# Layer 1 attention: a new order of the operations in a pipeline step on three engines

**Profile.** One profiled execution on the slowest core, in us unless ns is written; L12 is line 12 of the kernel. 1 busy time (PEld: TensorE's weight loads), 2 busy tenths in 40 slices (PEclk: granted clock), 3 DMA queues, 4 the chain that ended last, 5 costly groups with the idle time before them and its releaser, 6 DMA issues.

```text
span 397.6 us, 8109 instructions
## 1 busy us (share of the span) xinstructions
PE 339.7 (85%) x2511; PEld 251.2 (63%) x2516; DVE 257.6 (65%) x750; ACT 238.0 (60%) x837; POOL 151.0 (38%) x253
## 2 busy tenths in 40 slices
PE   2899899799799758899999999999999999726332
PEld 2487476477467446678787787777877777514022
DVE  2657537836855674555775857677585867645966
ACT  2545946746755732876767767667676675426370
POOL 3032141341332211453654636556463454414004
PEclk9999979979978968999999999999999999966955
DMA  7820000000000010000000000000000000000003
GB/s 199 214 66 0 21 2 1 21 0 0 0 0 0 0 54 0 2 0 2 3 2 2 1 2 3 2 1 2 2 2 2 0 2 3 0 2 0 0 0 106
DMA packets 12482, 7.13 MB, mean 18 GB/s; under 512 B 3808, under 2 KB 12000, under 8 KB 12448
## 3 DMA queue, kind: packets, MB, share of 16 engines
q1 hardware_dynamic: 11728, 6.51, 6.3%
q10 hardware_dynamic: 720, 0.20, 0.2%
HBM read 5.66 MB, written 1.05 MB: 17 GB/s over the span
## 4 chain that ended last, share of the span: by engine, by line
PE 64%; DVE 18%; issue 5%; POOL 4%; ACT 4%; DMA 2%; SPq 1%; DVEq 1%; POOLq 0%; ACTq 0%
PE psum L858 13%; PE psum L966 9%; PE psum L1152 9%; PE psum L862 7%; PE psum L1166 7%; PE psum L864 4%; PE psum L863 4%; PE psum L996 2%; DVE work L1371 2%; POOL rstd L480 2%; PE psum L1053 2%; DVE st L1362 2%; DVE hgm L1624 2%; DMA KT<-in_L_xattn_Wkv 2%; DVE KT L1621 2%
## 5 line engine op out<-in xcount | busy, mean ns | idle before, releaser
L801 ACT ACTIVATE work<-psum,nmx 128x129 f32<-128x129 f32 x256 | 84.6, 389 | 9.4 <-DVE nmx L1518 9.4
L858 PE MATMUL psum<-ident,work 128*128 128x128 f32 (+2 forms) x416 | 69.8, 296 | 13.9 <-DVE work L1371 4.5
L1512 DVE COPY work<-psum 128x512 f32<-128x512 f32 x64 | 43.9, 686 | 50.3 <-PE psum L858 49.6
L858 PEld LDWEIGHTS psum<-ident,work 128*128 128x128 f32 (+2 forms) x416 | 48.1, 149 | 32.1 <-issue 15.5
L560 POOL TENSOR_TENSOR work<-work,rden 128x512 f32<-128x512 f32 x64 | 67.9, 1061 | 0.0
L862 PE MATMUL psum<-split 128*128 128x256 f32 (+2 forms) x128 | 58.3, 455 | 0.0
L801 ACT ACTIVATION_READ_ACCUMULATOR work<-psum,nmx 128x1 f32 x256 | 51.1, 200 | 0.0
L792 ACT ACTIVATE work<-psum 128x256 f32<-128x256 f32 x56 | 21.5, 384 | 44.4 <-PE psum L864 44.4
L966 PE MATMUL psum<-KT,work 64*128 64x129 f32 x512 | 45.8, 298 | 2.0 <-DVE den L1528 1.3
L1518 DVE TENSOR_REDUCE nmx<-psum 128x4 f32<-128x516 f32 x64 | 44.3, 692 | 3.4 <-PE psum L966 3.4
L864 PE MATMUL psum<-split 128*128 128x256 f32 (+2 forms) x128 | 45.7, 357 | 0.0
(11 more groups left out here) (180 smaller groups left out, 534.1 us busy)
## 6 DMA issues: line engine op xcount, KB each, us to landing
KT<-in_L_xattn_Wkv SPq DMA_DIRECT2D x2, 384.0 KB, 5.5
X<-in_x SPq DMA_DIRECT2D x1, 768.0 KB, 7.5
out_x<-X SPq DMA_DIRECT2D x3, 256.0 KB, 2.3
work<-in_ctx SPq DMA_DIRECT2D x3, 192.0 KB, 2.5
work<-in_L_xattn_Wq SPq DMA_DIRECT2D x1, 512.0 KB, 7.7
KT<-in_L_xattn_Wout SPq DMA_DIRECT2D x1, 512.0 KB, 5.5
work<-in_L_xattn_Wout SPq DMA_DIRECT2D x1, 512.0 KB, 4.3
X<-in_x SPq DMA_DIRECT2D x1, 256.0 KB, 3.0
```

The lines of the kernel that those rows point to most:

```text
L801: ins = act.activation(Sx[n % 4][:, j, :], psum[:, here, (j // 2) * K1:(j // 2 + 1) * K1], ACT.Exp, bias=nmx[n % 2][:, j:j + 1], accum_out ...
L858: return pe.transpose(dst, src, ident[0:m, 0:m])
L1512: dve.tensor_copy(PTs[m % 2], bank[4]).then_inc(pt_out.sem, 1)
```

**Old kernel.**

- time, median of 3 runs: 395.47 us (395.14 to 403.57)
- the profiled execution: its own time, its span: 399.51 us, 397.6 us
- busy over the span: TensorE, VectorE, ScalarE, GpSimd: 339.7, 257.6, 238.0, 151.0 us
- attention of layer 1 in the trace: about 155 to 350 us
- mean of one: maxima (L1518), transposes' copy (L1512), division (L560): 692, 686, 1061 ns
- mean of one: exponent (L801), reading its sum: 389, 200 ns

**Reference program.**

```python
def _L1_xattn_ref(x, context, mask, g_norm, null_kv, Wq, Wkv, Wout, g_out):
    x = layer_norm(x, g_norm)
    q = x @ Wq
    k, v = jnp.split(context @ Wkv, 2, axis=-1)
    ...                                   # to 16 heads; null key and value joined to k and v
    sim = jnp.einsum('bhid,bhjd->bhij', q * sqrt_scale, k * sqrt_scale)
    sim = jnp.where(full_mask[:, None, None, :], sim, max_neg)
    attn = jax.nn.softmax(sim, axis=-1)
    out = jnp.einsum('bhij,bhjd->bhid', attn, v)
    out = out.transpose(0, 2, 1, 3).reshape(b, -1, INNER) @ Wout
    return layer_norm(out, g_out)

x = x + jnp.tanh(g_xattn[1]) * _L1_xattn_ref(_layernorm(x), ctx_768, ...)
x = x + jnp.tanh(g_ffn[1]) * _L1_ffn_ref(_layernorm(x), ...)
```

**Modification.** TensorE's step goes from transposes, scores, query chunk, output product, null products, values to transposes, output product, query chunk, null products, scores, values. ScalarE copies the output of unit n-3 (not n-4) in step n, after the query chunk and ahead of the exponents. VectorE does the denominators of n-1 and the maxima of n at the end of its step, behind the norm work. The pair's later work moves one step earlier.

```diff
         T_LAG, WO_LAG = 3, 4
-        PNT_AT, NULL_AT, Y_AT, STATS_AT, X3_AT, XN4_AT = 9, 10, 12, 13, 15, 16
+        PNT_AT, NULL_AT, Y_AT, STATS_AT, X3_AT, XN4_AT = 9, 10, 11, 12, 14, 15
...
             for n in range(LAST + 1):            # ScalarE
+                if q_chunk(n):
+                    q_chunk_evac(*q_chunk(n))
                 t = pair_at(n, Y_AT)
                 if t is not None:
                     y_evac(t)
-                if live(n - WO_LAG):
-                    o_evac(n - WO_LAG)
-                t = pair_at(n, NULL_AT)
+                if live(n - T_LAG):
+                    o_evac(n - T_LAG)
+                t = pair_at(n, PNT_AT)
                 if t is not None:
                     pn_evac(t)
-                if q_chunk(n):
-                    q_chunk_evac(*q_chunk(n))
                 if live(n):
                     exponents(n)
...
             for n in range(LAST + 1):            # TensorE
                 if live(n - T_LAG):
                     p_transposes(n - T_LAG)
-                if live(n) and n > 0:
-                    scores(n)
+                if live(n - WO_LAG):
+                    out_proj(n - WO_LAG)
                 if q_chunk(n):
...
                     q_proj(t, c, bank[6][:, 0:2 * S]).then_inc(q_done.sem, 1)
-                if live(n - WO_LAG):
-                    out_proj(n - WO_LAG)
                 t = pair_at(n, NULL_AT)
                 if t is not None:
                     null_out(t)
                 t = pair_at(n, PNT_AT)
                 if t is not None:
                     null_transposes(t)
+                if live(n) and n > 0:
+                    scores(n)
                 if live(n - T_LAG):
...
             for n in range(LAST + 1):            # VectorE
                 if live(n - T_LAG):
                     p_evac(n - T_LAG)
-                if live(n):
-                    maxima(n)
-                if live(n - 1):
-                    denominators(n - 1)
                 t = pair_at(n, STATS_AT)
                 if t is not None:
                     out_norm(t)
...
                 t = pair_at(n, XN4_AT)
                 if t is not None:
                     next_norm(t)
+                if live(n - 1):
+                    denominators(n - 1)
+                if live(n):
+                    maxima(n)
```

**Predicted.** TensorE was taken to set the pace, with VectorE's order deciding. A loss of 2.5 us in each of seven pairs, 17.5 us, with filling and draining nothing net, on top of the kernel before gave 413 us, range 402 to 423.

**After the run.** Run time went up by 2.9%.

The changed kernel takes 409.04 us (median of 10 runs, 405.56 to 414.91) against 397.64 us for the kernel before (10 runs, 394.3 to 403.57): a ratio of 1.0291, 95% interval 1.0244 to 1.0338. It is slower, by 11.4 us of medians. The profiled execution took 412.18 us (span 410.2 us).

A forecast was written before the change was run, and what follows sets the result against it.

The forecast's parts named there:

- TensorE sets the pace, and its reordering gains little: Attention: TensorE busy 25.00 of 25.00 us; gaps of about 0.1 us a step, eaten by output's copy; steps near 2.8 us.
- Denominators ahead of maxima close a loop of maxima, exponents and denominators: VectorE and ScalarE, each attention step: these three become a serial loop of about 2.65 us, still fitting in 2.8 us.
- The norm work ahead of the denominators delays them: VectorE, per pair: output norm, residual and next norm delay denominators by about 0.9, 1.6 and 1.2 us; loop 21.2 to 24.9.
- bursts that TensorE can't make up: Attention: delays come in bursts, so 2.5 us lost per pair; seven pairs affected, 17.5 us in all.
- Filling and draining: Start and end of the attention pipeline: the new order is worth about nothing net.
- The other side: Attention: the three-step lag absorbs the norms, TensorE stays full, saved gaps leave 394 us; faster 0.04, same 0.13.

**Why the prediction was right, and where its sum was off.**

The prediction was slower, 413 us with a range of 402 to 423; measured were 409.04 us.

**The main cause.** VectorE's norm work (once a pair of batch rows: output norm, residual, next norm) was moved ahead of the softmax denominators, and GpSimd does the power that a norm needs only after the division that needs those denominators. So VectorE's residual waited for GpSimd, GpSimd for VectorE's denominators, and these for VectorE's output norm. With GpSimd's power moved ahead of the division and nothing else touched, the changed kernel took 395.72 us beside 398.99 us for the kernel before; the stretch of seven pairs in the attention went from 172.3 to 157.4 us (159.6 before the change), and TensorE's idle time from 175 to 325 us went from 8.85 us to none. The loss is this ring's. It has two parts, the wait and what the wait brings the residual into: in five pairs the late residual met GpSimd's preparation of the next pair's input and took 1.27 us in place of 0.60. There TensorE's step with the residual took 4.05 us, and 3.39 us in the sixth pair, where it did not meet it, against 2.8 us of an undisturbed step.

**TensorE sets the pace, and its reordering gains little.** Right. The prediction left regular steps near 2.8 us; they were 2.81 us before and 2.79 us in the changed kernel (values from 241.18 to 243.97). The output's copy does fit behind the transposes, barely: in one such step it ended at 242.28 us, and the output product started at 242.33. With GpSimd's power moved ahead a pair took 2.2 / 7, or 0.3 us, less than before. So a small part of the gaps was saved, which the prediction gave up whole to the copy. Between 175 and 325 us the weight loads of the scores (L966), each time behind the transposes, had this idle time in the kernel before,

```profile
PEld psum L966 <- issue: 8.7, 52, 0.2
```

and this one with GpSimd's power moved ahead:

```profile
PEld psum L966 <- issue: 1.5, 7, 0.2
```

The Trainium skill, "TensorEngine Tiling (Array Packing)", section "Key Properties", says that a change of the tiling mode drains TensorE; the trace agrees in that the gap of 0.2 us stood where 64-row scores followed 128-row transposes and went with that neighbourhood, but no run here isolates it.

**Denominators ahead of maxima close a loop of maxima, exponents and denominators, given as 2.65 us, that still fits.** Right, with the loop shorter than given: where nothing else held VectorE the maxima started 2.47 us apart (230.41, 232.88 and 235.35 us). With the norm work last and this loop in place the kernel took 399.01 us, ratio 1.0051.

**The norm work ahead of the denominators delays them, and with them maxima and exponents.** Right in kind, and for the residual the chain through GpSimd was named. The delays per pair behind output norm, residual and next norm were given as 0.9, 1.6 and 1.2 us; the trace has about 0.8 (exponents done at 243.56, denominators at 244.40), 2.3 (246.83 to 249.17) and 1.3 us (228.75 to 230.07). The second was too small because the residual ran beside GpSimd and took 1.27 us instead of 0.60. The third came out by luck: it was given as the norm's own length, up to 1.46 us, with no wait. The next norm took only 0.60 us, and the delay is its wait of 1.19 us for GpSimd's power, the same ring a second time.

**The step that was off in size is the one from these delays to a loss.** The prediction added the delays to eight loops and had 24.9 us against 23.4 us of TensorE's work, 1.5 us over. It then took 2.5 us a pair for bursts that TensorE can't make up, 17.5 us in all, with no working for the extra 1.0 us. Measured were 12.7 / 7 = 1.8 us a pair (1.9 in five of them). The bursts are real: with the measured sizes the same sum gives 8 x 2.47 + 4.5 = 24.3 us, only 0.9 over, and yet a regular pair took 25.3 us where it had taken 23.4. The loss arises in single steps. Against the kernel with GpSimd's power moved ahead, TensorE's step with the late residual lost 1.3 us, the three steps after it, the late next norm among them, 0.2 to 0.4 us each, and the other four nothing. The lag of three steps, between the scores of a unit and the use of its probabilities, absorbs the output norm's delay of 0.8 us whole: after it the values still followed at 2.79 and 2.78 us. The same norm work in the same place cost nothing once the waits for GpSimd were gone, by GpSimd's order or by moving the residual one step and the next norm two steps later (395.73 us, ratio 0.9976). So the mis-sized term is the loss per pair, 2.5 us against 1.8.

The time of 413 us came nearer than this term, as it was counted from 395.5 us, the median of three runs; ten runs of the kernel before gave 397.64 us. That nearness is luck.

**Filling and draining.** Given as nothing net, which is left open. From the first maxima to the first copy of a pair's output it took 32.4 us before and 33.9 us in the changed kernel, though that copy stands one step earlier in the new order; but a part of this ran at a clock of 0.77 where the kernel before had 1.00. From the last such copy to the end of the last next norm both took 5.6 us.

**The other side.** That the lag of three steps absorbs all the norm work, TensorE stays full and the time comes to 394 us did not come true for this kernel. It comes near with GpSimd's power ahead of the division: 395.72 us, with TensorE never idle from 175 to 325 us.

**What to carry to other kernels.**

When two engines work in fixed lists, look for rings before moving work within one list: follow who waits for whom through every list, because an operation moved ahead of another can make a third engine hold up the first. Ask of each delay whether the pipeline's lag absorbs it, step by step and not as a sum over a pair: here a delay of 0.8 us cost TensorE nothing and one of 2.3 us cost it 1.3 us. And look for the mend on the engine that has time to spare: here two small operations of GpSimd (0.19 and 0.70 us) moved ahead of a long one (1.04 us) shortened seven pairs by 14.9 us.

**What the runs showed of the hardware.**

- The residual (two SBUF inputs, 128x128, two of them) took 0.60 us in the kernel before and 1.27 us in the changed kernel, where GpSimd's CAST and subtraction of 0.40 and 0.73 us lay beside it; 1.22 us beside a GpSimd product of 1.04 us. The Trainium skill, "SBUF — State Buffer", section "SBUF: two separate sides", says that a VectorE operation with two SBUF inputs and a GpSimd operation that reads SBUF lock one pair of ports against each other for a whole instruction; the trace agrees, as the residual lost 0.67 and 0.62 us, and in the changed kernel's sixth pair, with no GpSimd operation beside it, took 0.61 us. In the kernel with residual and next norm moved later the long residual cost nothing, as no wait stood ahead of it.
- The next norm, too, can last longer beside GpSimd: in the kernel before it took 1.46 us once, beside GpSimd's division, and 0.60 us in the other seven pairs. In the changed kernel, where GpSimd was waiting, it always took 0.60 us.
